# Keeping eleven weight blocks in the on-chip memory, evicting the first queries on VectorE, and another order of loads at the beginning

## The edit

`NK`, the number of tiles whose K is worked ahead, goes from 4 to 3; these three are fed together, block by block of Wk and Wv as they land, and the statistics of the next tiles are put ahead of the V evictions. SyncE issues the first four loads of the weight stream, after block 6 of Wv. Eleven of the 20 blocks of W1 that are rounded in the first stage (`h1`) stay in parts of the on-chip memory that are free for a while, from the mean to the rounding, and are not loaded twice. Wq is loaded in four pairs at tiles 22 to 25, and Wout at tile 29. The q of the first group are evicted by VectorE with their bias alone; kv is multiplied into the rows of Wout instead, for all groups. In the second stage the norms of the queries are formed after the next product, and two roundings of W come ahead of the residual at the first tile of each group.

```diff
...
-NK = 4
+NK = 3
+NFIRST = 5
...
-    wseq = [("m1", i) for i in range(32)] + [("m2", i) for i in range(18)]
-    for i in range(14):
-        wseq.append(("q1", i))
-        wseq.append(("m2", 18 + i))
-    wseq += [("q1", i) for i in range(14, NQ1)]
+    holds = ([kb4[:, q * D:(q + 1) * D] for q in range(4)]
+             + [hold_o[:, q * D:(q + 1) * D] for q in range(3)]
+             + [hold_z[:, (12 + q) * D:(13 + q) * D] for q in range(4)])
+    NHELD = len(holds)
+    held_at = {NQ1 - NHELD + q: holds[q] for q in range(NHELD)}
+    held = list(held_at)
+    rounds = held[7:9] + held[:4] + held[9:] + held[4:7]
+    wseq = ([("m1", i) for i in range(32) if i not in held_at] + [("m1", i) for i in held]
+            + [("m2", i) for i in range(12)])
+    m2s = iter(range(12, 32))
+    q1s = iter(range(NQ1 - NHELD))
+    for k in range(NHELD):
+        wseq += [("h1", rounds[k])] + [("m2", i) for i in islice(m2s, 2)]
+        if k % 2 == 1:
+            wseq.append(("q1", next(q1s)))
+    wseq += [("m2", i) for i in m2s] + [("q1", i) for i in q1s]
     NW = len(wseq)
-    wstep = [j for j in range(NK, NT) for _ in range(3)]
-    assert len(wstep) == NW
+    wstep = [NK - 1 if i < NFIRST else min(NK + (i - NFIRST) // 3, NT - 1) for i in range(NW)]
...
-            sy.wait_ge(kwl[2].h, 16)
             load_x(2)
-            sy.wait_ge(kwl[5].h, 16)
+            sy.wait_ge(kwl[6].h, 16)
             load_x(3)
...
+                if j == 2:
+                    sy.wait_ge(bkm.h, 2)
+                    sy.wait_ge(vwl[6].h, 16)
+                    for n in range(4):
+                        wl[n].inc(sy.dma_start(out=wslot(n), in_=w1_src(wseq[n][1])), 16)
...
-                if j == 12:
-                    for c in range(8):
+                if 22 <= j < 26:
+                    gp.wait_ge(wca.h, held_done(j - 22))
+                    for c in (2 * (j - 22), 2 * (j - 22) + 1):
                         wql.inc(gp.dma_start(out=wq[:, c * D:(c + 1) * D],
                                              in_=wqkv_d[c * 128:(c + 1) * 128, 0:D]), 16)
-                if j == 20:
+                if j == 29:
+                    gp.wait_ge(wca.h, held_done(4, 5, 6))
                     for c in range(6):
                         wol[0].inc(gp.dma_start(out=wout[:, c * D:(c + 1) * D],
                                                 in_=wout_d[c * 128:(c + 1) * 128, :]), 16)
...
+            def load_w(n):
+                i = wload[n]
                 kind, ch = wseq[i]
                 src = w2_src(ch) if kind == "m2" else w1_src(ch)
-                wl[i % 4].inc(sc.dma_start(out=wslot(i % 4), in_=src), 16)
+                if kind == "m1" and ch == held[0]:
+                    sc.wait_ge(pd.h, NK)
+                    sc.wait_ge(acd.h, 3)
+                wl[n % 4].inc(sc.dma_start(out=wplace(i), in_=src), 16)
...
+                if kind in ("q1", "h1"):
+                    r = round_no[i]
+                    if r == 0:
                         sc.wait_ge(msc.h, 1)
-                    if ch >= 2:
-                        sc.wait_ge(q1d.h, ch - 1)
-                    wca.inc(sc.activation(out=r8[:, (ch % 2) * 1024:(ch % 2 + 1) * 1024],
-                                          in_=wslot(i % 4), func=AF.Identity,
+                    if r >= 2:
+                        sc.wait_ge(q1d.h, r - 1)
+                    wca.inc(sc.activation(out=r8[:, (r % 2) * 1024:(r % 2 + 1) * 1024],
+                                          in_=held_at[ch] if kind == "h1" else wplace(i),
+                                          func=AF.Identity,
                                           scale=mc[:, 1:2], bias=cst[:, 2:3]))
...
+                    junk = wplace(i)
+                    if i not in ring_of:
+                        junk = jk[:, :]
+                        sc.drain()
+                    wca.inc(sc.activation(out=junk, in_=wplace(i), func=AF.Abs,
                                           accum_out=wpart[:, col:col + 1]))
...
-                if s == 0 and e == 0:
-                    sc.wait_ge(kvr.h, 1)
-                    sc.wait_ge(tpd.h, NT)
+                if s % 2 == 1:
+                    src = ps.rearrange("p (r k) -> p r k", r=4)
                 if s >= 1:
                     sc.wait_ge(atm.h, 4 * (s - 1) + e // 2 + 1)
-                if s % 2 == 1:
-                    src = ps.rearrange("p (r k) -> p r k", r=4)
-                sc.activation(out=qchunk(s, e), in_=src, func=AF.Identity,
-                              scale=kvc[:, e:e + 1], bias=kvc[:, 8 + e:9 + e])
+                    sc.activation(out=qchunk(s, e), in_=src, func=AF.Identity,
+                                  bias=cols[:, C_BQ + e:C_BQ + e + 1])
+                else:
+                    sc.wait_ge(q0e.h, e + 1)
...
+            for u in range(NK):
+                transposes(u)
+                if u == 0:
+                    bias_rows(1)
+                te.wait_ge(hev.h, u + 1)
+                if u >= 1:
+                    te.wait_ge(bkd.h, u)
+                for c in range(2):
+                    te.wait_ge(kwl[c].h, 16)
+                    kv_part(u, 0, c)
+            for c in range(2, 8):
+                te.wait_ge(kwl[c].h, 16)
+                for u in range(NK):
+                    mm = kv_part(u, 0, c)
+                    if c == 7:
+                        kvm.inc(mm)
+            for c in range(8):
+                te.wait_ge(vwl[c].h, 16)
+                for u in range(NK):
+                    if c == 0:
+                        te.wait_ge(kve.h, u + 1)
+                    mm = kv_part(u, 1, c)
+                    if c == 7:
+                        kvm.inc(mm)
+                if c in (4, 7):
+                    transposes(NK + c // 7)
...
-                if t == 0:
-                    te.wait_ge(wol[0].h, 16 * 6)
                 if t >= 2:
                     te.wait_ge(x2d.h, t - 1)
                 if t == 0:
                     te.wait_ge(qrd.h, 6)
                 for c in range(8):
-                    if i == 0:
+                    if t == 0:
+                        te.wait_ge(wsd.h, c + 1)
+                        te.wait_ge(q0e.h, c + 1)
+                    elif i == 0:
                         te.wait_ge(qrd.h, 8 * s + c + 1)
-                    if t == 0 and c == 6:
-                        te.wait_ge(wol[1].h, 16 * 2)
-                    if i == 0 and c == 7:
-                        query_norms(s)
...
                 attn(s, i)
                 if s + 1 < NG:
                     q_mm(s + 1, 2 * i)
+                    if i == 0:
+                        query_norms(s)
                     q_mm(s + 1, 2 * i + 1)
+                elif i == 0:
+                    column_sums(0, 4)
+                    query_norms(s)
+                    column_sums(4, 8)
...
+                if n >= 1:
+                    evac_t(n - 1)
+            evac_t(2)
+            for u in range(NK):
+                evac_k(u)
+            for n in range(3, 6):
+                stats_a1(n)
+                rstd(n)
+                if n == 4:
+                    evac_t(3)
+            evac_v(0)
+            product(0)
+            evac_t(4)
+            evac_v(1)
+            product(1)
+            evac_v(2)
+            product(2)
...
+            def q0_evac(e):
+                dv.wait_ge(qmm.h, e + 1)
+                q0e.inc(dv.tensor_scalar(out=qchunk(0, e), in0=qpsum(0, e),
+                                         scalar1=cols[:, C_BQ + e:C_BQ + e + 1],
+                                         scalar2=None, op0=ALU.add))
+
+            def scale_wout(c):
+                if c == 0:
+                    dv.wait_ge(wol[0].h, 16 * 6)
+                if c == 6:
+                    dv.wait_ge(wol[1].h, 16 * 2)
+                w = wout[:, c * D:(c + 1) * D]
+                wsd.inc(dv.tensor_scalar(out=w, in0=w, scalar1=kvc[:, c:c + 1],
+                                         scalar2=None, op0=ALU.mult))
+
+            dv.drain()
+            dv.wait_ge(tpd.h, NT)
+            for e in range(5):
+                q0_evac(e)
             dv.wait_ge(kvf.h, 1)
             dv.tensor_copy(out=kvc[:, 0:8], in_=mis[:, 8:16])
+            q0_evac(5)
             dv.drain()
-            kvr.inc(dv.tensor_tensor(out=kvc[:, 8:16], in0=kvc[:, 0:8],
-                                     in1=cols[:, C_BQ:C_BQ + 8], op=ALU.mult))
+            for c in range(4):
+                scale_wout(c)
+            q0_evac(6)
+            for c in range(4, 8):
+                scale_wout(c)
+            q0_evac(7)
             for t in range(NT):
                 s, i = t // 4, t % 4
                 if i == 0:
+                    for h in halves[t][:2]:
+                        clip2(h)
...
```

More of the change, by code:

```diff
@@ L3 @@
 from contextlib import ExitStack
+from itertools import islice
 import concourse.bass as bass
@@ L79, in build_program @@
         pass
+    with nc.sbuf_tensor("hold_z", [128, 4 * T], F32) as hold_z:
+        pass
```

(165 more changed lines are left out.)

13 lines of the change are left out of this document (6 added, 7 removed).

## What the kernel has to compute

```python
h   = layernorm(x)                                 # x: 4096 x 1024 for each core
q, k, v = split(h @ Wqkv + bqkv)                   # Wqkv: 1024 x 3072
q = q / norm(q);  k = k / norm(k)
kv  = sum over tokens of k * v                     # one row of 1024
x   = x + (q * kv) @ Wout + bout
# ternary(w): s = 1 / mean(|w|);  clip(round(w * s), -1, 1) / s
h   = gelu(layernorm(x) @ ternary(w1).T + b1)      # w1: 4096 x 1024
x   = x + layernorm(h) @ ternary(w2).T + b2        # w2: 1024 x 4096
```

## Baseline

| | before |
|---|---|
| time, median of 3 runs | 1455.76 us (1451.89 to 1685.65) |
| time of the profiled execution | 1449.08 us |
| span of the slowest core in it | 1447.5 us (cores: 1433.8 to 1447.5) |
| TensorE (PE) busy | 1374.5 us, 95% |
| VectorE (DVE) busy | 986.6 us, 68% |
| ScalarE (ACT) busy | 732.5 us, 51% |
| GpSimd (POOL) busy | 600.5 us, 41% |
| moved by DMA | 170.38 MB |

### One profiled run, no edit

How to read it: one execution, slowest core, us unless ns; L and a number is a source line. 1 busy time by engine, 2 the same in 40 slices (tenths; PEclk the granted TensorE clock), 3 DMA queues, 4 the chain that set the end, 5 groups by cost and what they waited for, 6 DMA issues and landing times.

```text
span 1447.5 us, 22412 instructions; the slowest of 8 cores (1433.8 to 1447.5 us)
## 1 busy us (share of the span) xinstructions
PE 1374.5 (95%) x6624; PEld 646.0 (45%) x6724; DVE 986.6 (68%) x1692; ACT 732.5 (51%) x1142; POOL 600.5 (41%) x425
## 2 busy tenths in 40 slices
PE   4999798979999989999999999999999999999998
PEld 2444344434444444444444444444444444444443
DVE  3588687838988977699557458467467457466566
ACT  3277677758777763570371370460560550650740
POOL 2234242346565653374271271370470560550650
PEclk9999999999999999999999999999999999999999
DMA  9589999728677774401200300300300301201201
GB/s 185 153 237 266 279 284 282 265 73 240 208 238 219 221 228 175 145 2 44 73 1 1 117 4 27 117 30 1 117 30 16 102 30 35 83 1 46 72 1 59
DMA packets 54273, 170.38 MB, mean 118 GB/s; under 512 B 6277, under 2 KB 6281, under 8 KB 53129
## 3 DMA queue, kind: packets, MB, share of 16 engines
q10 hardware_dynamic: 29810, 84.53, 19.0%
q1 hardware_dynamic: 19736, 76.03, 16.1%
q0 software_dynamic: 4608, 8.39, 3.7%
HBM read 139.57 MB, written 37.75 MB: 122 GB/s over the span
## 4 chain that ended last, share of the span: by engine, by line
PE 73%; DMA 12%; DVE 5%; issue 3%; ACT 3%; DVEq 2%; POOL 1%; ACTq 1%; POOLq 0%; SPq 0%
PE y1p L900 29%; PE y2p L926 20%; DMA wst<-w1t 6%; PE kvps L757 4%; PE y2p L953 4%; PE patt L857 4%; DMA wst<-w2t 4%; PE q0ps L802 2%; PE q1ps L802 2%; DMA wkv<-wqkv 2%; PE y1p L926 2%; PE y2x L926 2%; DVE z1T L1119 1%; DVEq L1135 1%; DVE xr L1131 1%
## 5 line engine op out<-in xcount | busy, mean ns | idle before, releaser
L900 PE MATMUL y1p<-z1T,w1q 128*128 128x512 bf16 x2001 | 442.5, 380 | 6.1 <-ACT h4r L703 3.4
L703 ACT ACTIVATE h4r<-y1p,cols_sb,mc 128x512 bf16<-128x512 f32 x256 | 198.8, 777 | 368.1 <-PE y1p L900 362.2
L517 POOL TENSOR_TENSOR accq<-accq,sqb 128x512 f32<-128x512 f32 x248 | 330.5, 1333 | 121.3 <-ACT sqb L694 117.8
L900 PEld LDWEIGHTS y1p<-z1T,w1q 128*128 128x128 fp8e4 x2048 | 200.8, 98 | 247.2 <-issue 8.1
L1191 DVE TENSOR_SCALAR h4T<-h4r,cols_sb 128x512 bf16<-128x512 bf16 x256 | 107.0, 418 | 185.8 <-ACT h4r L703 185.6
L757 PE MATMUL kvps<-wkv,z1T 128*128 128x512 bf16 x999 | 231.2, 387 | 1.3 <-issue 0.2
L1206 DVE TENSOR_TENSOR y2x<-y2x,h4r 128x512 f32<-128x512 f32 x237 | 164.1, 692 | 0.5
L452 POOL TENSOR_TENSOR acc<-acc,vb 128x1024 f32<-128x1024 f32 x32 | 75.8, 2369 | 203.8 <-DVE vb L1048 203.8
L694 ACT ACTIVATE sqb<-h4r 128x512 f32<-128x512 bf16 x256 | 157.6, 619 | 0.2 <-POOL accq L517 0.2
L514 POOL COPY accq<-sqb 128x512 f32<-128x512 f32 x8 | 5.3, 668 | 364.8 <-ACT sqb L694 364.8
L757 PEld LDWEIGHTS kvps<-wkv,z1T 128*128 128x128 bf16 x1024 | 101.0, 100 | 118.7 <-issue 9.7
(11 more groups left out here) (133 smaller groups left out, 1714.8 us busy)
## 6 DMA issues: line engine op xcount, KB each, us to landing
xr<-x SPq DMA_DIRECT2D x64, 512.0 KB, 5.7
wst<-w1t ACTq DMA_DIRECT2D x52, 512.0 KB, 6.7
wst<-w2t ACTq DMA_DIRECT2D x32, 512.0 KB, 6.3
x2scr<-xr ACTq DMA_DIRECT2D x32, 512.0 KB, 3.9
wst<-w2t ACTq DMA_DIRECT2D x64, 256.0 KB, 4.1
x2r<-x2scr SPq DMA_DIRECT2D x32, 512.0 KB, 4.0
out<-x2r SPq DMA_DIRECT2D x32, 512.0 KB, 4.4
wst<-w1t ACTq DMA_DIRECT2D x24, 256.0 KB, 4.3
```

The source lines that it names most:

```text
L517: aqd.inc(gp.tensor_tensor(out=a, in0=a, in1=b, op=ALU.add))
L703: gld.inc(sc.activation(out=h4r[:, (m % 4) * 512:(m % 4 + 1) * 512], in_=y1p[m % 2][:, :], func=AF.Gelu, scale=mc[:, 0:1], bias=cols[:, C_ ...
L900: mm = te.matmul(out=y1p[m % 2][:, :], lhsT=w1q[:, c * H + m * 128:c * H + (m + 1) * 128], rhs=zmoving(zslot(g), c), start=(c == 0), stop= ...
```

## On the chip

Faster: a run takes 2.5% less time than it did.

The changed kernel takes 1416.22 us (median of four runs, 1415.44 to 1421.59), the kernel before 1452.85 us in the same comparison (median of three runs, 1451.89 to 1455.76). The ratio is 0.9745, with a 95% interval of 0.9713 to 0.9777. In the profiled execution the cores' spans went from 1433.8 to 1447.5 us down to 1404.6 to 1414.8 us; core 6 is now the slowest, core 0 was it before.

The account below looks back on a forecast made before the run. The prediction took TensorE, busy 95% of the span and interrupted by waits for data in the first two stages, as the bound. Its terms, 11 + 4 + 6 + 7 + 4 = 32 us off about 1452, gave 1420 us, range 1402 to 1442.

Parts of the forecast that it names:

- The stalls and the clock beside them: First stage, around 145 and 220 us: 11 of 14.7 us lost to late normalised tiles taken back, 4 us for clock.
- The beginning: First tiles: three tiles fed block by block bring two V products of 3.5 us forward, 6 us after new evictions.
- The transition: First attention at 300 us: q evicted by VectorE and kv moved into Wout shorten the wait for ScalarE's evictions, 7 us.
- The second stage: Reordering in the second stage takes perhaps 4 of 6.2 us that TensorE loses there, and the like.
- The other side: Full DMA: the earlier stream only moves the collision; late x tiles at Wq's pairs return the first stage's gain, leaving 1441 us.

## Afterwards

### Why the prediction was right, and where it wasn't

The forecast was a gain of 32 us, to 1420 us; the kernel took 1416.22 us, 36.6 us less than the kernel before in the same comparison (1452.85 us) and 32 us less than it took in two later ones (1448.74 and 1448.09 us).

The main cause is the one named. Loads of Wq and Wout, put on top of a weight stream that already filled DMA, made the stream's blocks late, ScalarE waited for them, and with it the normalised tiles for TensorE. With the order of the weight stream put back alone (nothing held, all of Wq at tile 12, Wout at tile 20) the kernel took 1431.38 us in place of 1416.22 us, 10.0 us more on the median core, and ScalarE again waited for single blocks that took 15.76 and 14.77 us. Between tiles 16 and 26 the change gains 18.3 us in two steps, 11.1 us where Wq was loaded and 7.2 us where Wout was.

The two steps have different reasons. For Wq it is the room that the held blocks make: with these blocks read a second time and Wq still in pairs, TensorE came 9.3 us later at the new place of Wq, behind one block that took 15.99 us; with the blocks held and Wq issued at once it came only 3.9 us later. Spreading alone moves the stall. The room is not idle time of DMA, nor do the blocks land much sooner: while Wq is on its way DMA is as busy as it was before (a share of 1.01 against 1.00 over 40 us), and single blocks still take up to 13.8 us (16.1 before). But fewer of them are needed there, so that ScalarE loses 4.9 us to late blocks in place of 17.0, and TensorE nothing. For Wout the place is enough: behind the stream it cost nothing, even with the blocks read twice.

Term by term:

- The stalls and the clock beside them, 11 + 4 us: the first stage gained 17.8 us from tile 8 to tile 31, on the median core. The two steps give 18.3 us, which covers the 14.7 us of idle time and leaves 3.6 us for the clock. The 3.7 us kept back for pairs of Wq that meet the stream were not needed with the blocks held. About 1 us went between tiles 13 and 16; the chain of waits runs through ScalarE there, which drains around every held block, and with nothing held only 0.1 us went.
- The beginning, 6 us: 3.1 us by tile 8. The V products did come forward (on core 6 those of three tiles were done at 43.2 us; before, on core 0, the first began at 46.95 us), but the step "after new evictions are paid" left out a wait. ScalarE now takes five weight blocks ahead of the normalisation of tile 6, and the fifth isn't there. From the timeline of ScalarE in the changed kernel (start, us, instruction, idle before):

```profile
56.83 1.06 ACT L607 ACTIVATE wst<-wst 128x1024 f32<-128x1024 f32 x1 [4.77 <-DMA wst<-w1t]
```

  and from TensorE's timeline:

```profile
60.91 1.01 PE L791 MATMUL tps<-identb,h 128*128 128x128 bf16 x8 [5.69 <-ACT h L620]
```

  The kernel before had a wait for a normalised tile here as well, 3.1 us, with products at a lower clock behind it. So the change didn't bring a wait where there was none; the longest one grew from 3.1 to between 3.6 and 6.6 us, by core. Taking the blocks one tile later brought the same kind of wait, 6.4 us on core 0, at a later tile, and a lowest time of 1423.41 us. How much a better order could bring is open.
- The transition, 7 us: 7.1 us from the sum of kv to the first tile of the second stage, as forecast, but not for the reason forecast, and only for a while. The forecast took all of the 7.2 us that TensorE idles there as waits for ScalarE's evictions; in the kernel before these are 2.4 and 1.1 us, and 3.7 us are a wait for GpSimd's sum of squares, which the norms of the queries need. The later norms ended that one: with the first q evicted by ScalarE again the stretch is 27.3 us (kv in q) and 27.4 us (kv in Wout), against 30.7 us before. VectorE together with kv in Wout gave the other 3.7 (23.6 us). Of the 7.1 us, 3.3 us are given back by tile 4; TensorE waits 2.1 us for a normalised tile on the way, while VectorE is busy 27.73 of 30 us. VectorE had evicted the first q, scaled Wout, and done two roundings ahead of the first residual; which of these costs the 3.3 us isn't shown. By the end, evicting on VectorE is worth nothing: with ScalarE evicting and kv in Wout the median core takes 1410.7 us, in the changed kernel 1411.3 us. What stays to the end is kv in Wout, 3.3 us against kv in q (1414.6 us); how much of the later norms' 3.4 us stays, no run shows.
- The second stage, 4 us: 4.6 us from tile 4 to tile 27; from there to the end 0.7 us are lost.
- The other side, that pulling the stream forward only moves the collision to Wq's pairs: it does, by 9.3 us, when the blocks are read twice, and not in the change.

The sum, 3.1 + 17.8 + 4.0 + 4.6 - 0.7 = 28.8 us, is that of the median core in one execution of each kernel; the slowest core gained 32.7 us there and the medians of the runs differ by 36.6 us. That the total came so close is in part luck: the stalls brought 2.8 us more than was counted, the beginning 2.9 and the transition 3.0 us less. The term that was furthest off for its size is the beginning, by half.

### What to carry to other kernels

Count DMA time for each step of the pipeline, stream and tile together, before you place an occasional load: here, where the steps were full, spreading that load only moved its stall, and either something else had to leave those steps or the load had to go where the stream had ended. Memory that is free for a while can pay for this: eleven blocks kept on chip removed 5.76 MB, just where Wq was loaded. DMA stayed full there; what counted was that the engine that drives the stream needed fewer of the late blocks. When a path is shortened by giving work to an idle engine, look at what that engine must do next: nearly half of the transition's gain was given back four tiles later, and at the end ScalarE did as well as VectorE.

### What the runs showed of the hardware

Loads that convert from 4 to 2 bytes cost DMA about twice as much for each byte written as the plain ones: by the queue lines of the changed kernel, 3.9% of the engines' span for 8.39 MB against 17.4% for 78.13 MB, 0.46 against 0.22% for each MB. By what is read (16.78 MB) it is 0.23% for each MB, about the plain price. So Wq, 2.1 MB as written, takes the room of about 4.2 MB, an estimate from these shares.

While such loads are on their way, single blocks of the plain stream took 15.76 to 16.07 us in three kernels; the median of all blocks of W1 and W2 of that size is 6.2 to 6.7 us in the kernels before and after. By the Trainium skill, "DMA: Bandwidth & Descriptors", section "Queues, rings and completion order", each DMA engine takes turns between the queues that have work, a packet at a time; the trace agrees in so far as a block takes over twice its usual time while GpSimd's queue has work beside the queues of ScalarE and SyncE.

A wait can cost more than its length. In the changed kernel, behind the 5.69 us in front of tile 6, the granted clock is 0.86 from 60 to 80 us, and the same two products take longer than later (chain of waits, start, us, what):

```profile
61.92 8.85 PE kvps L800 x32
...
139.00 6.91 PE kvps L800 x32
```

That is 1.9 us on top of 5.7. In the kernel before, the two products behind its wait of 3.1 us took 8.76 us, where two later ones took 7.07 us (TensorE's timeline, core 0).
